# Order and grouping of the opening loads in a batched attention kernel on eight cores

**Trace summary.** The page is one execution under the profiler, slowest core; times in us unless marked ns, Lnnn a source line. Parts: engine busy times, 40 slices in busy tenths (PEclk is TensorE's granted clock), DMA queues, the critical chain, the costliest instruction groups (busy, mean ns, idle before and its releaser), DMA issues.

```text
span 367.3 us, 8392 instructions; the slowest of 8 cores (366.6 to 367.3 us)
## 1 busy us (share of the span) xinstructions
PE 354.0 (96%) x2761; PEld 338.3 (92%) x2761; DVE 283.7 (77%) x565; ACT 239.1 (65%) x378; POOL 160.2 (44%) x143
## 2 busy tenths in 40 slices
PE   8899999999999999999999999999999999999990
PEld 6699999999999999999999999999999999999990
DVE  2777976678878887787878878787888888897663
ACT  4687677766667585766758586666867666575410
POOL 2525515643555534355554434555443445331540
PEclk9999999999999999999999999999999999999997
DMA  6300016166564737446452654555256453622113
GB/s 195 105 4 2 1 56 134 42 175 142 171 138 113 188 113 191 154 145 146 135 175 94 194 154 143 144 161 165 92 158 172 151 138 140 149 117 58 60 59 115
DMA packets 28412, 45.78 MB, mean 125 GB/s; under 512 B 3152, under 2 KB 20560, under 8 KB 28368
## 3 DMA queue, kind: packets, MB, share of 16 engines
q1 hardware_dynamic: 28224, 44.97, 42.4%
q10 hardware_dynamic: 144, 0.26, 0.2%
HBM read 26.08 MB, written 19.14 MB: 123 GB/s over the span
## 4 chain that ended last, share of the span: by engine, by line
PE 88%; DVE 3%; issue 3%; ACT 2%; POOL 2%; DMA 1%; DVEq 0%; SPq 0%; POOLq 0%; ACTq 0%
PE att_ps L916 58%; PE score_ps L871 15%; PE turn_ps L905 4%; PE turn_ps L907 4%; PE turn_ps L906 4%; DMA x_sb<-x 1%; DVE neg_max L621 1%; POOL x_lo L351 1%; ACT probs L490 1%; POOL vt L358 1%; ACT vt L460 1%; DVE queries L600 0%; DVE last_stats L720 0%; PE turn_ps L890 0%; PE turn_ps L891 0%
## 5 line engine op out<-in xcount | busy, mean ns | idle before, releaser
L916 PEld LDWEIGHTS att_ps<-values,probs 128*128 128x128 f32 x2048 | 247.7, 191 | 11.6 <-issue 1.3
L916 PE MATMUL att_ps<-values,probs 128*128 128x129 f32 x2048 | 249.4, 274 | 0.4 <-POOL values L365 0.2
L490 ACT ACTIVATE probs<-score_ps,neg_max 128x1024 f32<-128x1024 f32 x128 | 142.6, 1114 | 97.7 <-DVE neg_max L621 97.4
L621 DVE TENSOR_REDUCE neg_max<-score_ps 128x1 f32<-128x1024 f32 x128 | 155.8, 1218 | 29.5 <-PE score_ps L871 28.0
L871 PE MATMUL score_ps<-queries 96*128 96x512 f32 x256 | 86.1, 418 | 1.1 <-ACT probs L490 1.1
L381 POOL TENSOR_TENSOR y_sb<-y_sb,x_sb 128x1024 f32<-128x1024 f32 x15 | 35.6, 2376 | 83.4 <-ACT y_sb L500 82.9
L351 POOL TENSOR_TENSOR x_lo<-x_sb,x_hi 128x1024 fp32r<-128x1024 f32 x15 | 35.4, 2361 | 64.8 <-ACT x_hi L449 64.7
L358 POOL TENSOR_TENSOR vt<-vt,value_bias 128x512 f32<-128x512 f32 x32 | 40.8, 1274 | 14.8 <-ACT vt L460 14.8
L673 DVE SCALAR_TENSOR_TENSOR pre<-att_ps,col_inv,vt 128x128 f32<-128x128 f32 x128 | 37.6, 346 | 6.1 <-DVE col_inv L664 2.6
L871 PEld LDWEIGHTS score_ps<-queries 96*128 96x128 f32 x256 | 40.0, 190 | 1.9 <-issue 1.4
L374 POOL TENSOR_TENSOR values<-vt,values 128x256 f32<-128x256 f32 (+1 forms) x45 | 33.6, 759 | 6.2 <-DVE values L654 6.2
(11 more groups left out here) (89 smaller groups left out, 210.9 us busy)
## 6 DMA issues: line engine op xcount, KB each, us to landing
x_sb<-x SPq DMA_DIRECT2D x15, 512.0 KB, 5.1
out<-y_sb SPq DMA_DIRECT2D x15, 512.0 KB, 2.7
shuffle<-squares SPq DMA_DIRECT2D x14, 512.0 KB, 5.5
shuffled<-shuffle SPq DMA_DIRECT2D x56, 128.0 KB, 3.4
q_stage<-q_shuffle SPq DMA_DIRECT2D x39, 128.0 KB, 4.2
queries<-q_shuffle SPq DMA_DIRECT2D x39, 128.0 KB, 4.2
q_shuffle<-q_parts SPq DMA_DIRECT2D x13, 256.0 KB, 2.8
x_sb<-x SPq DMA_DIRECT2D x2, 256.0 KB, 3.7
```

What stands on the lines that cost most here:

```text
L490: act.activation(to, score, ACT.Exp, bias=neg_max[:, p, k:k + 1], accum_out=row_sum[:, p, k:k + 1]).then_inc(exp_done, 1)
L621: dve.tensor_reduce(neg_max[:, b % 2, k:k + 1], score_ps[:, k % 2, :], AX.X, ALU.max, negate=True).then_inc(max_done, 1)
L916: done = pe.matmul(att_ps[:, (b * NO + g) % 2, at:at + VW], probs[:, b % 2, i, j * P:(j + 1) * P], values[:, b % 2, i, :], start=(i == 0 a ...
```

**Starting point.**

- time, median of 3 runs: 369.93 us (368.94 to 393.77)
- profiled execution: its own time: 368.85 us
- profiled execution: span of the slowest core: 367.3 us
- spans of the eight cores: 366.6 to 367.3 us
- granted TensorE clock, mean of each core: 0.992 to 0.995
- busy: PE, DVE, ACT, POOL: 354.0, 283.7, 239.1, 160.2 us
- share of the chain that ended last: PE, DVE, ACT, DMA: 88%, 3%, 2%, 1%

**Computes.**

```python
x_q = einsum('dc,bcn->bnd', wq, x)          # queries and keys share wq
x_k = einsum('dc,bcn->bdn', wq, x)
attn = softmax(einsum('bnd,bdm->bnm', x_q, x_k), axis=-1)
attn = attn / (1e-9 + attn.sum(axis=1, keepdims=True))
x_v = einsum('dc,bcn->bdn', adj, x) + bv
x_r = einsum('bdn,bnm->bdm', x_v, attn)
t = einsum('dc,bcn->bdn', adj, x - x_r) + bt
t = (t - bn_mean) * rsqrt(bn_var + 1e-5) * gamma + beta
out = layernorm(x + (x + relu(t)), axis=-1, eps=1e-5)
```

**Modification.** The two constant arrays become one, 128 x 256, which is loaded first. The first map follows in one transfer, and the queue then waits until it has landed before it issues the second map's load. ScalarE rounds `wq` ahead of the first half of x; VectorE makes `wq_lo` and `bn_scale` ahead of the split of that half. The zero products of TensorE become 10 and 6 (from 10, 4 and 3), with none between the constant products and the scores.

```diff
-        adj_sb = sb("adj_sb", [P, C])
-        weights_sb = sb("weights_sb", [P, P])
-        wq_sb = weights_sb[:, 0:REP]
-        vec = weights_sb[:, REP:P]
+        const_sb = sb("const_sb", [P, P + C])
+        wq_sb = const_sb[:, 0:REP]
+        vec = const_sb[:, REP:P]
+        adj_sb = const_sb[:, P:P + C]
...
-        WARM = (10, 4, 3)
+        WARM = (10, 6)
...
-            sp.dma_start(x_sb[:, 0, HALVES[0]], x[0][:, HALVES[0]]).then_inc(first_half_loaded, 16)
-            sp.dma_start(weights_sb[:, :], weights).then_inc(weights_loaded, 16)
-            sp.dma_start(x_sb[:, 0, HALVES[1]], x[0][:, HALVES[1]]).then_inc(x_loaded[0], 16)
-            sp.dma_start(adj_sb[:, :], adj).then_inc(adj_loaded, 16)
+            sp.dma_start(const_sb[:, :], constants).then_inc(constants_loaded, 16)
+            sp.dma_start(x_sb[:, 0, :], x[0]).then_inc(x_loaded[0], 16)
+            sp.wait_ge(x_loaded[0], 16)
             for b in range(1, XSLOTS):
                 sp.dma_start(x_sb[:, b, :], x[b]).then_inc(x_loaded[b], 16)
...
-            pool.wait_ge(adj_loaded, 16)
+            pool.wait_ge(constants_loaded, 16)
...
-                if b == 0 and half == 0:
-                    act.wait_ge(first_half_loaded, 16)
-                else:
-                    act.wait_ge(x_loaded[b % XSLOTS], 16 * (b // XSLOTS + 1))
+                act.wait_ge(x_loaded[b % XSLOTS], 16 * (b // XSLOTS + 1))
...
+            act.wait_ge(constants_loaded, 16)
+            act.copy(wq_hi[:, :], wq_sb[:, :]).then_inc(wq_hi_done, 1)
             round_x(0, 0)
-            act.wait_ge(weights_loaded, 16)
-            act.copy(wq_hi[:, :], wq_sb[:, :]).then_inc(wq_hi_done, 1)
             round_x(0, 1)
...
-            dve.wait_ge(weights_loaded, 16)
+            dve.wait_ge(constants_loaded, 16)
             dve.tensor_scalar(bn_veps[:, :], vec[:, VAR:VAR + 1], EPS_BN, None, ALU.add).then_inc(bn_chain, 1)
-            split_first_x(0)
             dve.wait_ge(wq_hi_done, 1)
             dve.tensor_tensor(wq_lo[:, :], wq_sb[:, :], wq_hi[:, :].bitcast(F32), ALU.subtract).then_inc(wq_lo_done, 1)
             dve.wait_ge(bn_inv_done, 1)
             dve.scalar_tensor_tensor(bn_scale[:, :], vec[:, GAMMA:GAMMA + 1], 0.5, bn_inv[:, :],
                                      ALU.mult, ALU.mult).then_inc(bn_chain, 1)
+            split_first_x(0)
             split_first_x(1)
...
-            keep_warm(WARM[2])
             for t in range(START_SLOTS):
```

More of the change, by code:

```diff
@@ L45, with attention_kernel @@
 QUERIES = 32
-def attention_kernel(nc, x, adj, weights, shuffle, q_shuffle, out):
+def attention_kernel(nc, x, constants, shuffle, q_shuffle, out):
     B, C, N = x.shape
@@ L129, in attention_kernel @@
         turn_ps = ctx.enter_context(nc.psum_tensor("turn_ps", [P, 2 * BANK], F32))
-        weights_loaded = sem("weights_loaded")
-        adj_loaded = sem("adj_loaded")
+        constants_loaded = sem("constants_loaded")
         x_loaded = [sem(f"x_loaded{i}") for i in range(XSLOTS)]
-        first_half_loaded = sem("first_half_loaded")
         made_const = sem("made_const")
@@ L1072, in build_program @@
     x = nc.dram_tensor("x", [maps, channels, n], F32, kind="ExternalInput").ap()
-    adj = nc.dram_tensor("adj", [channels, channels], F32, kind="ExternalInput").ap()
-    weights = nc.dram_tensor("weights", [channels, P], F32, kind="ExternalInput").ap()
+    constants = nc.dram_tensor("constants", [channels, P + channels], F32, kind="ExternalInput").ap()
     shuffle = nc.dram_tensor("shuffle", [2, P // SQ, SQ, P // SQ, n * SQ // P], F32, kind="Internal").ap()
@@ L1077, in build_program @@
     q_shuffle = nc.dram_tensor("q_shuffle", [2, P // SQ, SQ, 2, n * SQ // P], F32, kind="Internal").ap()
-    attention_kernel(nc, x, adj, weights, shuffle, q_shuffle, out)
+    attention_kernel(nc, x, constants, shuffle, q_shuffle, out)
     return nc
@@ L1089 @@
     shared = {
-        "adj": np.ascontiguousarray(arrays['adj']),
-        "weights": np.ascontiguousarray(np.concatenate(columns, axis=1)),
+        "constants": np.ascontiguousarray(np.concatenate(columns + [arrays['adj']], axis=1)),
     }
```

**After the run.** About level: a run takes 0.21% more time than it did.

| | before | after |
|---|---|---|
| time, median of 20 runs | 368.90 us (368.48 to 424.96) | 369.77 us (369.18 to 370.76) |
| ratio to the kernel before, 95% interval | 1 | 1.0021 (1.0015 to 1.0027) |
| profiled execution: span of the slowest core | 367.3 us | 368.4 us |
| profiled execution: spans of the eight cores | 366.6 to 367.3 us | 365.8 to 368.4 us |

The change costs 0.2%, about 0.8 us. Two of the 20 runs before (393.77 and 424.96 us) and one run in each of three experiments were disturbed, and all ratios and all later figures leave such runs out.

The account below looks back on a forecast made before the run. The prediction took TensorE to bound the kernel from about 35 us (96% busy), so only the opening could shift. Sum: 369.93 less 0.5, with 0.1 for the spread between runs: 369.3 us, range 368.2 to 370.6.

Parts of the forecast that it names:

- When the map lands: In the opening, the whole first map of x, 512 KB in one transfer, was estimated to land near 5.4 us.
- strongest way to the other side: Whole map lands only at 6.6 us, ScalarE's casts end 1 us later, removed products pay 0.67 of it: 370.3 us.
- What giving up the early half costs: ScalarE's casts, four in a row, end near 9.6 us against 9.9: only 0.2 to 0.3 us of gain remain.
- The clock: On TensorE, a lower granted clock for the scores would add to the unfavourable 370.3 us; no size given.
- The zero products ahead of the scores: Their 0.67 us on the chain goes; of 0.9 us in all, only about 0.5 us reach the first row maximum.
- The late second map: Asked for at about 5.5 us instead of 2.91; up to 3 us later costs nothing, since POOL idles 3.35 us.

**Why the prediction was wrong.**

The prediction was 369.3 us: a gain of 0.5 us, and 0.1 for the spread, on the 369.93 known then. Measured were 369.77 us, inside its range of 368.2 to 370.6, but beside 368.90 us for the kernel before: slower by 0.2%, so the direction was wrong. That the time itself lies near is luck: the 369.93 was a median of three runs, 1.0 us above that of twenty, and this covered an error of 1.4 us in the difference (0.5 gained by the forecast, 0.9 lost).

The main cause of the measured outcome is the queue's order, constants ahead of the map. It makes the first map land late on most cores (a median of 6.4 us over the eight cores, no sooner than its second half did before), while work that used to be done on the early half now waits for that landing. With the map asked for first and the constants second, and ScalarE's and VectorE's work ordered to match, the kernel took 368.49 us, ratio 0.9987 (0.9978 to 0.9996), against 1.0021 for the change. The engines' order is not what did it: in the changed kernel VectorE was done with the constants 0.76 us or more before it could start on the map, on every core.

- **When the map lands: the step that failed.** The prediction took 5.4 us for the whole map, from the first half's 2.7 us for 256 KB and a queue free of the other maps. Measured on eight cores: 4.98 to 6.79 us. The first half's time was that of the transfer that stood first; the map now stood second. With the map first, still in one piece, it was in by 4.4 to 5.4 us. The prediction's strongest way to the other side, a landing at 6.6 us, is nearly what happened; but it was priced at 0.3 us more than the kernel before, and 0.9 us were measured, with a lower clock that its price left out.
- **One core instead of eight.** The rows were those of one core, and the metric is the slowest of eight. The 2.7 us of the first half was among the shortest: over the eight cores that half was in at 3.78 to 4.72 us. Two cores (1 and 6) had the map by 5.1 us, made their first row maximum at 11.5 us, and ended in 365.8 us, 1.5 and 0.8 us below the same cores of the kernel before: better than forecast. They don't set the time.
- **What giving up the early half costs: held.** The forecast put four casts of ScalarE in a row behind the landing, ending 4.2 us after it; where the map came at 5.98 us they were over at 10.12, 4.1 us behind. On four cores the first row maximum now follows the landing by 6.25 us, against 5.7 before, although the removed zero products shorten that same stretch by 0.4. So about 1 us of work moved behind the landing; with the forecast's 5.4 us the row maximum would have come at 11.65 us, 0.5 us ahead of the median core of the kernel before (12.17), the gain that it gave. Sending the map in two halves behind the constants restored half the loss only (ratio 1.0009): the first half was then in at 5.8 us on the median core and the second close behind it.
- **The clock: named, but put at nothing in the sum.** The prediction mentioned a lower clock for the scores; it came earlier, in the projection. On the slowest core TensorE idled 2.0 us ahead of it, the granted clock fell to 0.50, and the stretch from landing to row maximum grew from 6.25 to 6.9 us. With 14 zero products at the start instead of 10, which shorten that idle time, no core fell, and the kernel took 369.21 us instead of 369.77: 0.15%, some 0.55 us.
- **The zero products ahead of the scores: held.** The forecast had 0.67 us of them on the chain, not all of which would reach the first row maximum. Left out of the kernel before, alone, they gave 0.9984 (0.9975 to 0.9993), about 0.6 us, with 0.4 us visible in the profile ahead of the first row maximum.
- **The late second map: held.** GpSimd still idled 2.2 us ahead of the first bias on the slowest core, and 0.39 us where the map came last, so the slack was nearly used up. Without the wait that delays the second map the changed kernel was slower, 1.0052.

The sum of the parts: 0.6 us gained by leaving out the zero products, 0.55 lost to the clock, and about 0.8 lost to a late map with more work behind it, make the 0.8 us measured; the last term is the remainder, not a measurement of its own. Nor did regrouping the loads gain anything even in its best order: leaving out the three zero products, with the loads of the kernel before, gave 0.9984, and the whole change with the map first 0.9987. Why a map behind 128 KB of constants lands so unevenly stays open. On the slowest core nine tenths of the bytes were in by 4.2 us and the last tenth came between 5.0 and 6.2 us. The Trainium skill ("DMA: Bandwidth & Descriptors", "Why a DMA increments its semaphore by 16 and not by 1") says that a transfer runs on up to 16 engines that finish independently, and counts as done with the last; such a tail agrees with it. Which engine was late, and why, no run here shows.

**What to carry to other kernels.**

In the opening, ask first for what has the most work behind it (here the map, worth 0.34% against constants first), and read landing times on all cores, not on one: the slowest sets the time, and a change can better the median core (366.4 against 366.6 us with half the map, the constants and the other half in that order) and lose on the slowest (367.6 against 367.3). A transfer's time from one place in the queue isn't its time from the next place. If TensorE has to wait for a load whose arrival varies, the filler ahead of it should reach close to the late arrival: four more zero products were worth 0.15% here. And try the parts of a change apart: here leaving out three zero products gave as much as the whole change did in its best order.

**What was not expected of the hardware.**

- The same 512 KB load, issued at 1.5 us on each of eight cores behind 128 KB of constants, landed between 4.98 and 6.79 us; issued first, at 1.07 us, between 4.38 and 5.38 us. Constants and map together, the same bytes, were in by 5.0 to 6.8 us in the one order and by 5.0 to 5.9 in the other.
- On the slowest core, after 2.0 us without a product, the granted clock fell to 0.50 about 0.6 us after TensorE had begun again (full from 7.00 to 8.00 us, 0.50 from 8.00), and it stayed there through three microseconds of nearly continuous work. So the price of an idle stretch was paid behind it, on products of 0.63 instead of 0.40 us. Four cores with 1.2 to 1.4 us of idle time kept the full clock; with the map in two halves behind the constants one core fell after 1.70 us.
- The granted clock of the profile read 1.00 on cores whose projection went at 0.63 to 0.71 us a product from start to end, where it had not yet shown any fall. In an opening the length of the products is the surer sign.
- Holding back four later loads of 512 KB was worth 1.1 us of 370 in the changed kernel. Without the wait the one map that mattered was in at 5.97 to 7.35 us (median 6.9 against 6.4), and six cores instead of two showed products at the slower length of 0.63 us late in the projection.
